# A four-layer graph network kernel with its engines' tasks and loads in another order, and 14 zeros matmuls spread singly

## The diff under test

Every engine's list and the list of loads are put in another order; no task but `warm` is added or dropped. `adj(0)` and the rows are loaded ahead of `xT(0)`, `x(0)`, `adjT(1)` and `x(1)` later, `xT(2)` and the conv2 weights (1,088 KB) earlier. Of the 16 zeros matmuls at the start 13 stay, and 14 more are put singly between the first tasks. The parts left out of the diff are of the same kind: single tasks moved by a few places.

```diff
--- before.py
+++ after.py
@@ -273,30 +273,30 @@
                 sp.dma_start(conv2_w, conv2).then_inc(ready["conv2_loaded"], 16)
 
             load_consts(0, D, "w0_hom")
+            load_adj(0)
+            load_rows()
             load_xT(0)
-            load_adj(0)
-            load_adjT(0)
-            load_rows()
             load_consts(D, START["ident"], "w0_het")
             load_consts(START["ident"], LAYER_START, "front_const")
-            load_x(0)
+            load_adjT(0)
             load_xT(1)
             load_adj(1)
+            load_adj(2)
+            load_x(0)
+            load_xT(2)
             load_adjT(1)
+            load_consts(LAYER_START, SPLIT_START, "layer_const")
             load_x(1)
-            load_consts(LAYER_START, SPLIT_START, "layer_const")
-            load_xT(2)
-            load_adj(2)
+            load_conv2()
+            load_adjT(2)
+            load_xT(3)
+            load_x(2)
             load_split(0)
-            load_adjT(2)
-            load_x(2)
-            load_conv2()
             load_split(1)
-            load_xT(3)
+            load_x(3)
             load_adj(3)
+            load_split(2)
             load_adjT(3)
-            load_x(3)
-            load_split(2)
             for g in range(BATCH):
 
...
@@ -411,50 +411,50 @@
             self_loops(1)
             degree_norm(2)
             layer_norm(0, 1)
+            split_conv2(0)
             layer_norm(1, 0)
-            split_conv2(0)
-            masks(0)
-            degree_norm(3)
             residual_conv(0)
-            residual_bias(1)
             split_conv2(1)
             split_conv2(2)
             split_conv2(3)
+            residual_bias(1)
+            degree_norm(3)
             near_edges(0)
             layer_norm(1, 1)
             layer_norm(0, 2)
             layer_norm(2, 0)
+            masks(0)
+            masks(1)
             self_loops(2)
+            self_loops(3)
             residual_conv(1)
-            masks(1)
+            near_edges(1)
             residual_bias(2)
-            near_edges(1)
...
@@ -634,155 +634,155 @@
                 act.wait_ge(ready["o_pT"], e + 1)
                 act.activation(oT_all[:], att[:, 0:N], ACT.Copy).then_inc(ready["oT_all"], 1)
 
+            round_rows()
             degree(0)
-            round_rows()
             front_hom(0)
             front_het(0)
             front_gate(0)
             degree(1)
             front_exp(0)
+            front_hom(1)
+            degree(2)
             front_het(1)
-            front_hom(1)
             front_gate(1)
-            front_gate(2)
-            degree(2)
+            front_het(2)
             keep_hT(0)
-            split_weights(0)
             front_exp(1)
             hidden(0)
-            front_hom(2)
-            front_het(2)
-            split_weights(1)
             split_conv2(0)
             split_conv2(1)
+            front_hom(2)
             split_conv2(2)
+            split_weights(0)
+            split_conv2(3)
+            split_weights(1)
             keep_x2T(0)
-            split_conv2(3)
+            keep_hT(1)
             degree(3)
-            keep_hT(1)
             conv1_out(0)
-            front_het(3)
+            front_gate(2)
+            split_weights(2)
+            front_gate(3)
             squares(0)
             round_factors(0)
             messages(0)
+            front_het(3)
             hidden(1)
             front_exp(2)
             nearness(0)
-            split_weights(2)
             conv_out(0)
             round_nmpT(0)
+            reset_gate(0)
             keep_x2T(1)
             front_hom(3)
-            reset_gate(0)
             candidate(0)
             update_gate(0)
             conv1_out(1)
             squares(1)
             round_factors(1)
-            front_gate(3)
             keep_x3T(0)
+            messages(1)
+            round_keys(0)
+            round_queries(0)
+            seed(0, 0)
+            front_exp(3)
+            seed(0, 1)
+            keep_values(0)
             nearness(1)
-            round_queries(0)
-            round_keys(0)
-            seed(0, 0)
-            seed(0, 1)
-            front_exp(3)
...
@@ -1069,56 +1069,56 @@
             front_mix(1)
             front_relu(1)
             front_elu(1)
-            split_weights(0)
             gin_out(0)
             gin_norm(0)
             front_norm(1)
+            split_weights(0)
             split_x2T(0)
             split_weights(1)
             embeddings(0)
             split_c1(0)
             front_mix(2)
             split_factors(0)
+            split_weights(2)
             front_relu(2)
             front_elu(2)
             gin_out(1)
-            setup_edges()
-            gin_norm(1)
             conv_residual(0)
             split_convT(0)
             split_nmpT(0)
-            split_x2T(1)
+            gin_norm(1)
             half_state(0)
             reset_state(0)
-            split_weights(2)
+            split_x2T(1)
             gru_difference(0)
             gru_out(0)
+            setup_edges()
+            split_c1(1)
             enter_moments(0)
-            split_c1(1)
             embeddings(1)
             enter_norm(0)
-            front_norm(2)
             split_factors(1)
             split_x3T(0)
             front_mix(3)
+            split_keys(0)
             split_queries(0)
-            split_keys(0)
-            conv_residual(1)
...
@@ -1515,22 +1515,36 @@
                     last = pe.matmul(att[:, N + t * D:N + (t + 1) * D], oT_all[:, t * P:(t + 1) * P], const("wo"), start=True, stop=True)
                 last.then_inc(ready["wo_p"], 1)
 
-            warm(16)
+            warm(13)
+            warm(1)
+            warm(1)
             project_hom(0)
             project_het(0)
+            warm(1)
+            warm(1)
             front_aggregate(0)
             project_hom(1)
             project_het(1)
+            warm(1)
+            warm(1)
+            warm(1)
+            warm(1)
             project_het(2)
+            warm(1)
             front_aggregate(1)
+            warm(1)
             gin_aggregate(0)
             gin_hidden(0)
+            warm(1)
+            warm(1)
+            warm(1)
             project_hom(2)
             gin_out(0)
+            front_aggregate(2)
+            project_het(3)
+            warm(1)
+            turn_x2(0)
             project_hom(3)
-            project_het(3)
-            turn_x2(0)
-            front_aggregate(2)
             gin_aggregate(1)
             embed(0)
             message(0)
@@ -1538,111 +1552,111 @@
             conv2_hi_hi(0, 0)
             conv2_hi_hi(0, 1)
             conv2_hi_lo(0, 0)
+            conv2_hi_lo(0, 1)
             distances(0)
             gin_out(1)
-            conv2_hi_lo(0, 1)
             conv2_lo_hi(0, 0)
             conv2_lo_hi(0, 1)
             near_sum(0)
+            reset_x(0)
             state_x(0)
-            turn_x2(1)
-            reset_x(0)
             gates_conv(0)
             gates_near(0)
+            turn_x2(1)
             update(0)
-            front_aggregate(3)
             embed(1)
             message(1)
             turn_y2(0)
             conv2_hi_hi(1, 0)
             conv2_hi_hi(1, 1)
+            front_aggregate(3)
+            turn_x3(0)
             conv2_hi_lo(1, 0)
-            turn_x3(0)
+            distances(1)
+            prime_score()
+            keys(0)
+            queries(0)
             conv2_hi_lo(1, 1)
-            prime_score()
-            distances(1)
-            queries(0)
-            keys(0)
             conv2_lo_hi(1, 0)
-            conv2_lo_hi(1, 1)
             values(0)
             scores(0, 0)
             gin_aggregate(2)
+            conv2_lo_hi(1, 1)
+            gin_hidden(2)
+            near_sum(1)
+            scores(0, 1)
+            turn_weights(0, 0)
             state_x(1)
...
```

More of the change, by code:

```diff
@@ L434, in _ @@
             layer_norm(2, 1)
+            residual_conv(2)
             residual_bias(3)
-            residual_conv(2)
-            self_loops(3)
             near_edges(2)
+            masks(2)
+            edge_bias(2, 6)
             layer_norm(1, 3)
             layer_norm(2, 2)
+            layer_norm(3, 0)
+            masks(3)
+            residual_conv(3)
             near_edges(3)
[L442 to L445, removed]
             edge_bias(2, 7)
-            masks(3)
             edge_bias(3, 0)
+            layer_norm(2, 3)
             edge_bias(3, 1)
-            layer_norm(2, 3)
             edge_bias(3, 2)
             edge_bias(3, 3)
+            layer_norm(3, 1)
             edge_bias(3, 4)
@@ L456, in _ @@
             edge_bias(3, 7)
-            layer_norm(3, 1)
             layer_norm(3, 2)
@@ L681, in _ @@
             round_factors(1)
-            front_gate(3)
             keep_x3T(0)
-            nearness(1)
-            round_queries(0)
-            round_keys(0)
-            seed(0, 0)
-            seed(0, 1)
```

(211 more changed lines are left out.)

## The program it belongs to

```python
def L0(x, adj):                      # degree-normalised aggregation with a gate
    norm = (adj.sum(-1) + 1e-6) ** -0.5
    f_hom = (adj @ ((x @ theta) * norm)) * norm
    gate = sigmoid(x @ W_t + b_t)
    return elu(gate * f_hom + (1 - gate) * (x @ W_h))
def L1(x, adj):                      # GIN
    return relu(((1 + eps) * x + adj @ x) @ W1 + b1) @ W2 + b2
def L2(x):                           # conv of 17 taps, message passing, GRU
    h = bn2(conv17(relu(bn1(x @ conv1))));  x_conv = relu(h + x)
    s = x @ w_se.T + b_se
    A = exp(-(|s_i|^2 + |s_j|^2 - 2 s_i.s_j)) * mask         # mask = adj in the stack
    x_nmp = A @ relu(x @ w_msg.T + b_msg)
    return gru([x_conv, x_nmp], x)
def L3(x, edge, adj_mask):           # attention of 8 heads, masked, with an edge bias
    p = softmax(where(adj_mask, q @ k.T / 4 + edge * W_e[h], -inf))
    return (p @ v) @ W_o.T
for L in (L0, L1, L2, L3):
    x = layernorm(x + L(x, ...))
```

## The kernel as it stood

| | |
|---|---|
| time, median of 3 runs | 156.44 us (156.30 to 156.58) |
| the profiled execution's own time | 156.66 us |
| its span on the slowest core, core 4 | 154.8 us, mean granted clock of TensorE 0.956 |
| spans of the 8 cores | 152.4 to 154.8 us |
| core 0 | 152.4 us, mean granted clock 0.977 |
| busy on core 4: TensorE, VectorE, ScalarE, GpSimd | 134.8, 106.3, 97.8, 68.4 us |
| loads | up to about 25 us of the span, 6.05 MB |
| share of TensorE in the chain that ended last | 66% |

### One profiled run, no edit

How to read it: one execution, slowest core, us unless ns; L and a number is a source line. 1 busy time by engine, 2 the same in 40 slices (tenths; PEclk the granted TensorE clock), 3 DMA queues, 4 the chain that set the end, 5 groups by cost and what they waited for, 6 DMA issues and landing times.

```text
span 154.8 us, 3248 instructions; the slowest of 8 cores (152.4 to 154.8 us)
## 1 busy us (share of the span) xinstructions
PE 134.8 (87%) x1089; PEld 115.4 (75%) x1089; DVE 106.3 (69%) x364; ACT 97.8 (63%) x227; POOL 68.4 (44%) x98
## 2 busy tenths in 40 slices
PE   6875975894999999999999999999989997999740
PEld 2463953793999989896999789998958876689320
DVE  6047386699648897777867668897387895579441
ACT  3354376792146568998889699998927846456300
POOL 1047727695700591040117102035999349990202
PEclk9999699999599999999999999999999999999965
DMA  2799992000000000000000000000000000000200
GB/s 45 196 297 299 305 326 96 4 2 0 0 0 4 2 0 0 4 0 2 4 0 0 0 6 0 0 4 2 0 34 0 4 0 0 0 4 2 72 0 34
DMA packets 4052, 6.78 MB, mean 44 GB/s; under 512 B 450, under 2 KB 2372, under 8 KB 3908
## 3 DMA queue, kind: packets, MB, share of 16 engines
q1 hardware_dynamic: 4036, 6.57, 13.9%
HBM read 6.05 MB, written 0.52 MB: 42 GB/s over the span
## 4 chain that ended last, share of the span: by engine, by line
PE 66%; DVE 10%; issue 7%; DMA 5%; POOL 4%; SPq 3%; ACT 2%; POOLq 1%; DVEq 0%
PE layer_bank_b L1330 11%; PE turn_bank L1470 7%; DMA xT_in<-in_xT 5%; PE score_bank L1446 5%; PE att_bank L1497 4%; PE node_bank L1292 3%; PE node_bank L1277 3%; SPq L248 2%; PE turn_bank L1260 2%; PE node_bank L1285 2%; PE layer_bank_a L1361 2%; PE turn_bank L1476 2%; PE node_bank L1218 2%; POOL rstd L314 1%; PE layer_bank_b L1212 1%
## 5 line engine op out<-in xcount | busy, mean ns | idle before, releaser
L312 POOL TENSOR_SCALAR var_eps<-moments 128x2 f32<-128x2 f32 x16 | 4.4, 274 | 60.8 <-DVE moments L870 60.7
L1031 DVE CUSTOM_DVE_ANT_0 weights<-score_bank,mask 128x256 f32<-128x256 f32 x44 | 16.4, 419 | 3.8 <-issue 2.3
L1470 PE MATMUL turn_bank<-consts,weights 128*128 128x128 f32 x112 | 17.1, 275 | 1.1 <-ACT weightsT L624 0.4
L607 ACT ACTIVATE score_bank<-adj_in,minus_we 128x512 f32<-128x512 f32 x22 | 14.9, 688 | 3.0 <-DVE k_lo L1008 1.7
L615 ACT ACTIVATE weights<-weights,lowest 128x256 f32<-128x256 f32 x32 | 14.2, 506 | 0.3 <-DVE lowest L1031 0.3
L1470 PEld LDWEIGHTS turn_bank<-consts,weights 128*128 128x128 f32 x112 | 12.6, 140 | 2.4 <-issue 1.9
L314 POOL TENSOR_TENSOR rstd<-var_eps,minus_half 128x2 f32<-128x2 f32 x16 | 11.5, 717 | 1.3
L359 POOL TENSOR_TENSOR edge<-edge,mask 128x512 f32<-128x512 f32 x10 | 11.7, 1168 | 0.8
L624 ACT ACTIVATE weightsT<-turn_bank 128x512 f32<-128x512 f32 x12 | 7.2, 596 | 6.0 <-PE turn_bank L1476 5.7
L1330 PE MATMUL layer_bank_b<-c_lo,conv_hi 128*128 128x256 f32 x68 | 10.8, 307 | 0.0
L1330 PE MATMUL layer_bank_b<-c_hi,conv_lo 128*128 128x256 f32 x68 | 9.8, 295 | 0.0
(11 more groups left out here) (236 smaller groups left out, 415.3 us busy)
## 6 DMA issues: line engine op xcount, KB each, us to landing
weightsT<-in_conv SPq DMA_DIRECT2D x1, 1088.0 KB, 12.4
adj_in<-in_adj SPq DMA_DIRECT2D x4, 256.0 KB, 7.3
adjT_in<-in_adjT SPq DMA_DIRECT2D x4, 256.0 KB, 8.2
xT_in<-in_xT SPq DMA_DIRECT2D x4, 128.0 KB, 6.6
x_in<-in_x SPq DMA_DIRECT2D x4, 128.0 KB, 8.1
consts<-in_packed SPq DMA_DIRECT2D x1, 512.0 KB, 7.8
out<-result SPq DMA_DIRECT2D x4, 128.0 KB, 1.7
consts<-in_packed SPq DMA_DIRECT2D x1, 384.0 KB, 12.9
```

What stands on the lines that cost most here:

```text
L607: act.activation(score_bank(a, h)[:], adj_in[:, a].rearrange("p t m -> p (t m)"), ACT.Copy, scale=minus_we[:, h:h + 1]).then_inc(ready["se ...
L1031: dve.tensor_tensor_reduce(out=weights[:, h % GH, cols], in0=score_bank(a, h)[:, cols], in1=bias[:, cols], scale=1.0, scalar=HUGE, op0=ALU ...
L1470: last = pe.matmul(turn_bank(a, h)[:, k * N + t * P:k * N + (t + 1) * P], weights[:, h % GH, t * N + k * P:t * N + (k + 1) * P], const("id ...
```

## Timing with the edit

Change in run time: -4.2%.

The kernel after takes 149.85 us, median of 4 runs (149.07 to 150.80), against 156.51 us (156.30 to 156.66) for the kernel before on the same chip: a ratio of 0.958, 95% interval 0.952 to 0.964.

A forecast was written before the change was run, and what follows sets the result against it. TensorE was taken to bound the kernel from about 38 us on. Gains of 2.0 (start), 1.0 (dist_r) and 1.2 (second dip), less 0.6 (zeros) and 0.6 (new waits), made 3.0 us: 153.4 us, range 151.0 to 156.0.

The forecast's parts named there:

- The start: Ahead of about 38 us: third xT landing about 1.5 us earlier and the clock, partly parallel, give 2.0 us.
- The wait for dist_r: TensorE's 2.2 us wait ahead of the first graph's distances: expected 1.0 us less through later distances and earlier third-graph aggregation.
- The second stretch at 1.2 GHz: Clock dip behind the dist_r wait, 0.62 over 4.5 us: expected gone on most cores, gaining 1.2 us.
- the zeros: Cost of 11 more zeros matmuls on TensorE: 2.3 us if none hid in a wait, charged 0.6 us.
- new waits in the middle: Reordered middle of the kernel: new waits charged at 0.6 us.
- the zeros keep the clock up: Single zeros matmuls in TensorE's gaps before about 38 us; no size of their own, argued alongside the start's 2.0 us.
- The rival: VectorE's and ScalarE's chain sets the front's end, zeros push it, new middle waits bring a dip: 157.6 us; slower 0.12.

## Review

### Why the kernel became faster by twice what was forecast

The main cause is the order of GpSimd's front tasks. With ten of its tasks put back and all else of the change kept, the kernel took 153.00 us instead of 149.85 (ratios to the kernel before 0.980 and 0.958; their difference, times 156.3 us, is 3.5 us of the 6.6); with those tasks alone moved, it took 153.66 us where the kernel before took 156.30. GpSimd splits the conv's weights in pieces of 1.3 to 1.7 us. In the kernel before three of them ran beside the three VectorE instructions ahead of `dist_r`, the last one that the first graph's distances need. These three (`gated`, `mixed`, `dist_l`) took 1.49, 1.40 and 1.75 us, each ending 0.28 us behind one of the pieces, where undisturbed ones take 0.42 to 0.47 us. TensorE waited 2.2 us for `dist_r` and then, on five of the eight cores, ran about 3.4 us at 1.2 GHz (clock 0.83 over the 10 us from 34.0 to 44.0 us). In the kernel after the pieces start 4.8 us earlier, at 27.80 us, and only the last one still holds up an instruction of that chain (`gated`, 1.16 us).

The Trainium skill, "SBUF — State Buffer", section "SBUF: two separate sides", says of the port pair that VectorE and GpSimd share that it is "an exclusive lock, not a bandwidth split", which VectorE needs in its two-port modes or with two SBUF inputs against a GpSimd instruction that reads SBUF. By that rule, the traces agree: the three instructions have two SBUF inputs each, and each ended the same 0.28 us behind a GpSimd instruction with SBUF inputs.

Point by point:

- That TensorE bounds the kernel behind about 38 us, and that what is to be had lies ahead of it in its waits and in the low clock behind them, was right. From `near_sum(0)`, TensorE's task behind the distances and the conv of the first graph, to the end both kernels take 111.0 us, and the task itself starts at 37.34 instead of 43.77 us.
- The start was put at 2.0 us, from the third xT landing earlier and the clock. x2 of the first graph, the GIN layer's output, was turned 3.3 us earlier. Among the longest waits it named, one of 1.7 us for the pair of rows was skipped; TensorE waited 1.9 us for the third xT behind it all the same. The forecast also left out GpSimd's part: in the kernel before the first normalise of x2's group took 1.28 us beside the first conv split, while all four take 1.12 us after, and with GpSimd's tasks put back x2 was turned about 0.9 us later. With the loads' order undone the kernel was 2.0 us slower, the size of the term, but that is in part luck. TensorE waited only 0.6 us for the third xT in that run and kept the full clock up to 38 us; the time went where ScalarE's conv splits waited for the conv weights, with the third graph's `hom_in` behind them, for which TensorE waited 1.9 us.
- The wait for dist_r was put down to TensorE's and VectorE's order, with the third graph's aggregation issued earlier, and expected to shrink by 1.0 us; it went from 2.2 us to nothing. This is the step that failed: the forecast did not ask why VectorE took 1.4 to 1.8 us over instructions that take 0.4 us elsewhere in the trace, and gave GpSimd's order no term. The order of GpSimd's front tasks was worth 3.5 us. With only the three later splits put back behind the norm of the fourth graph's degree, the wait came back at 1.9 us in spite of the new order of TensorE, and the kernel took 152.21 us.
- The second stretch at 1.2 GHz was put at 1.2 us, and was right in kind. From the distances to `near_sum(0)` the slowest core took 6.0 us before and 3.3 us after; nine conv matmuls (some 1.1 us) moved ahead of the distances, and the other 1.6 us are put down to the clock. In the run with GpSimd's tasks put back, cores with and without the stretch ended 1.8 us apart.
- 0.6 us were charged for the zeros and 0.6 us for new waits in the middle. The middle cost nothing on balance (111.0 us twice). Without the spread zeros the kernel took 149.10 us, not distinguishable from 149.85 by the intervals.
- That the zeros keep the clock up was part of the argument and isn't borne out as a gain: without them and with the new loads, seven of eight cores kept the full clock in the profiled execution. With the old loads and the spread zeros all eight kept it up to 38 us. The old loads without the zeros were not tried with the new lists, so what the zeros give where the third xT comes late is open.
- The rival, in which VectorE's and ScalarE's chain sets the front's end and not the transfer, was half right: VectorE's chain did set it, and with the old loads ScalarE's. But the change shortened VectorE's chain, so it pointed to a larger gain and not to a loss.

The parts do not simply add up: the new loads and zeros without the other lists made 159.31 us, 3.2 us slower than the kernel before, and in that trace ScalarE waits 5.67 us for constants that now land behind the conv weights. What of the last 1.1 us or so (6.6 less 3.5 for GpSimd and 2.0 for the loads) belongs to TensorE's, VectorE's and ScalarE's orders was not separated, and 1.1 us is no more than the intervals of the parts leave open. Neither the place of the distances on TensorE nor `dist_l` and `dist_r` ahead of the third graph's `gated` and `mixed` on VectorE was tried by itself.

### What to carry to other kernels

When a chain waits on VectorE, compare each instruction's length with its twins elsewhere: here those that took three times as long, and ended just behind a GpSimd instruction, were held up by it, and moving the long GpSimd work out of that stretch, without making it shorter, gave the time back. Count a wait of TensorE together with the low clock that can follow it; here 2 us of wait brought some 1.8 us more on the cores where the clock fell. A new order of loads has to be read together with each engine's list: a task that waits for a load that was moved back stops everything behind it on its engine.

### What the runs showed of the hardware

VectorE's instructions beside GpSimd's were not slowed in proportion, they were held to its end: three in a row ended 0.28 us behind the end of three splits, and three again, 0.29 to 0.30 us behind, with GpSimd's old order put back. In the kernel after `gated` (1.16 us) ended 0.27 us behind the last split, and `mixed` (0.75 us) 0.29 us behind an addition of GpSimd (L401). It works the other way too: in the kernel after GpSimd's bias addition (L392), started while VectorE ran two subtractions with two SBUF inputs each, took 1.42 us instead of 0.48 us before and ended 0.27 us behind the second of them. The later splits stand behind it on GpSimd, so that by this reading they start some 0.9 us later. GpSimd's splits themselves took 4.23 us for three when they ran earlier, and 4.40 and 4.58 us beside VectorE's chain. The mask (L367, 1.95 us) beside the later normalises held them up little: with it, the three behind the first took 1.1 us together, against 0.84 us (three quarters of 1.12 us) without it.

Low clock stretches differ from core to core in one execution of the same program: in the kernel before, core 0 ran from 38.0 to 42.5 us at 1.00 and core 4 at 0.62, behind the same 2.2 us wait. Three cores kept 1.00 there, five showed 0.62 to 0.73. With only the later splits put back, all eight kept 1.00 behind the 1.9 us wait in the profiled execution, which took 150.84 us, while the other three runs took 151.99 to 152.85 us.
